# Projection of the next batch's queries and keys in twelve pieces within the attention steps

## The edit

The block between quads 0 and 1 goes. Each of its twelve pieces (four turns, eight products) is issued in one step of quad 0 (nine pieces) or quad 1 (three), behind the step's products with the values, into the bank of the maxima ring that the third of the step's maxima uses. ScalarE takes the high part between the second and third exponential of the step, VectorE the low part between the second and third reduces, and TensorE issues the second pair of maxima when the low part is done. The stores and loads of the projected queries and keys move along. The output's normalisation of the batch before moves from quad 0 to quad 2, that of batch 1's tokens from unit (0, 0) to the maxima ahead of it, `y` gets a buffer of its own, and the loop over batches is unrolled.

```diff
-        y = part_hi[:].bitcast(F32).rearrange("p a n -> p (a n)").rearrange("p (t e) -> p t e", e=E)
+        y = sb("d_y", [P, BT, E])
...
+        TURNS, PRODUCTS = 4, 8
+
+        def slot_of(unit, project, n):
+
+            if project is None:
+                return None
+            first = unit[1] * STEPS + n
+            return first if first < TURNS + PRODUCTS else None
+
+        def unit_at(u):
+            return divmod(u, QUADS)
+
+        def schedule(project_qk, project_v, attend, finish, settle):
 
             project_qk(0)
             project_v(0)
-            attend(None, (0, 0), None, None, None)
-            attend(None, (0, 1), (0, 0), None, None)
-            attend((0, 0), (0, 2), (0, 1), 1, None)
-            project_qk(1)
-
-            def turn_of_batches(b, more):
-                attend((b, 1), (b, 3), (b, 2), None, None)
-                attend((b, 2), (b + 1, 0), (b, 3), None, None)
-                attend((b, 3), (b + 1, 1), (b + 1, 0), b + 2 if more else None, None)
-                project_v(b + 1)
-                finish(b, True)
-                attend((b + 1, 0), (b + 1, 2), (b + 1, 1), None, b)
-                if more:
-                    project_qk(b + 2)
-
-            with eng.Fori(0, B - 2) as b:
-                turn_of_batches(b, True)
-            turn_of_batches(B - 2, False)
-            attend((B - 1, 1), (B - 1, 3), (B - 1, 2), None, None)
-            attend((B - 1, 2), None, (B - 1, 3), None, None)
-            attend((B - 1, 3), None, None, None, None)
+            attend(None, (0, 0), None, None, None, None)
+            attend(None, (0, 1), (0, 0), 1, None, None)
+            for u in range(QUADS * B):
+                b, quad = unit_at(u)
+                more = b < B - 1
+                if b and quad == 0:
+                    project_v(b)
+                    finish(b - 1, True)
+                attend((b, quad), unit_at(u + LAG) if u + LAG < QUADS * B else None,
+                       unit_at(u + 1) if u + 1 < QUADS * B else None,
+                       b + 2 if quad == 3 and b + 2 < B else None, b - 1 if quad == 2 and b else None,
+                       b + 1 if quad < 2 and more else None)
...
+                def attend(unit, ahead, turned, norm, settled, project):
+                    slots = [slot_of(unit, project, n) for n in range(STEPS)]
+                    products = [slot - TURNS for slot in slots if slot is not None and slot >= TURNS]
+                    for n in products if project is not None and unit[1] else []:
+                        if n < PRODUCTS - 1:
+                            store(project, n)
...
+                    for n in products:
+                        if not unit[1] or n == PRODUCTS - 1:
+                            store(project, n)
+                    if project is not None and unit[1]:
+                        for s in s_stored:
+                            sp.wait_ge(s, 64 * project + 64)
+                        load(sp, project, 0)
...
+                def turn_tokens(bank, n):
+                    g, half = n // 2, n % 2
+                    for t in range(GT):
+                        last = pe.transpose(banks[:, bank, t * P:(t + 1) * P],
+                                            xn[:, GT * g + t, half * P:(half + 1) * P], ident[:])
+                    last.then_inc(s_xt, 1)
+
+                def project_tile(bank, n):
+                    g, m, half = n // 4, n // 2 % 2, n % 2
+                    products(pe, banks[:, bank, :], [pr for kt in range(KT) for pr in split3(
+                        (w_hi[:, m, kt, half * P:(half + 1) * P], w_lo[:, m, kt, half * P:(half + 1) * P]),
+                        (xt_hi[:, g, kt, :], xt_lo[:, g, kt, :]))]).then_inc(s_qk, 1)
...
-                    if not is_first(b):
-                        pe.wait_ge(s_exp, SCORES * (4 * b - 3))
-                        pe.wait_ge(s_ctx, 2 * (4 * b - 4) + 1)
-                        pe.wait_ge(s_reduced, REDUCES * (4 * b - 1))
...
+                    def projection(n, slot):
+
+                        pe.wait_ge(s_reduced, REDUCES * mu + reduced(HEADS * n))
+                        bank = MAX_BANK + (HEADS * n + SLOTS) % BANKS
+                        if slot == 0:
+                            pe.wait_ge(s_xn, BT * (project + 1))
+                        if slot < TURNS:
+                            turn_tokens(bank, slot)
+                        else:
+                            pe.wait_ge(s_xt_lo, TURNS * (project + 1))
+                            project_tile(bank, slot - TURNS)
+
+                    def projected(slot):
+
+                        if slot < TURNS:
+                            pe.wait_ge(s_xt_lo, TURNS * project + 2 * (slot // 2) + slot % 2 + 1)
+                        else:
+                            pe.wait_ge(s_qk_lo, PRODUCTS * project + slot - TURNS + 1)
...
+                        slot = slot_of(unit, project, n)
                         for p in range(QPAIRS):
                             if unit is not None:
                                 scores(n, p)
                             if ahead is not None:
                                 if n == 2 and p == 0 and turned is not None:
                                     pe.wait_ge(s_top_rows, 4 * turned[0] + turned[1] + 1)
+                                if p == 1 and slot is not None:
+                                    projected(slot)
                                 maxima(n, p)
                             if p == 0 and unit is not None:
                                 if n:
                                     mix(n - 1)
                                 elif ends_late(quad - 1):
                                     mix(STEPS - 1, quad - 1)
+                            if p == 0 and slot is not None:
+                                projection(n, slot)
...
+                def turned_high(b, bank, n):
+                    act.wait_ge(s_xt, TURNS * b + n + 1)
+                    act.activation(xt_hi[:, n // 2, n % 2, :], banks[:, bank, :], ACT.Copy).then_inc(s_xt_hi, 1)
+
+                def projected_high(b, bank, n):
+                    act.wait_ge(s_qk, PRODUCTS * b + n + 1)
+                    if n >= RING or b:
+                        act.wait_ge(s_stored[n % RING], 64 * b + n // RING * 32)
+                    act.activation(part_hi[:, n % RING, :], banks[:, bank, :], ACT.Copy,
+                                   scale=1.0 if n // 2 % 2 else float(D) ** -0.5).then_inc(s_qk_hi, 1)
...
+                        if norm is not None:
+                            deviation(norm)
                         return
                     b, quad = unit
                     u = 4 * b + quad
                     for n in range(STEPS):
+                        slot = slot_of(unit, project, n)
                         for h in range(HEADS):
+                            if h == SLOTS and slot is not None:
+                                bank = MAX_BANK + (HEADS * n + SLOTS) % BANKS
+                                if slot < TURNS:
+                                    turned_high(project, bank, slot)
+                                else:
+                                    projected_high(project, bank, slot - TURNS)
...
+                def turned_low(b, bank, n):
+                    dve.wait_ge(s_xt_hi, TURNS * b + n + 1)
+                    dve.tensor_tensor(xt_lo[:, n // 2, n % 2, :], banks[:, bank, :],
+                                      xt_hi[:, n // 2, n % 2, :].bitcast(F32), ALU.subtract).then_inc(s_xt_lo, 1)
+
+                def projected_low(b, bank, n):
+                    dve.wait_ge(s_qk_hi, PRODUCTS * b + n + 1)
+                    dve.scalar_tensor_tensor(part_lo[:, n % RING, :], banks[:, bank, :],
+                                             1.0 if n // 2 % 2 else float(D) ** -0.5,
+                                             part_hi[:, n % RING, :].bitcast(F32), ALU.mult, ALU.subtract)\
+                       .then_inc(s_qk_lo, 1)
...
+                        slot = slot_of(unit, project, n)
                         if ahead is not None:
                             if n == 0:
                                 dve.wait_ge(s_top, mu)
                             for h in range(HEADS):
+                                if h == SLOTS and slot is not None:
+                                    bank = MAX_BANK + (HEADS * n + SLOTS) % BANKS
+                                    if slot < TURNS:
+                                        turned_low(project, bank, slot)
+                                    else:
+                                        projected_low(project, bank, slot - TURNS)
```

More of the change, by code:

```diff
@@ L1523, in ends_late @@
             return quad in (1, 2)
-        def schedule(eng, project_qk, project_v, attend, finish, settle):
+        TURNS, PRODUCTS = 4, 8
[7 more added lines that the diff above has]
+        def schedule(project_qk, project_v, attend, finish, settle):
             project_qk(0)
             project_v(0)
```

(139 more changed lines are left out.)

## The computation

```python
def _L1_attn_ref(x, Wq, Wk, Wv, Wo):
    ...
    q = (x @ Wq.T).reshape(b, s, H, HD).transpose(0, 2, 1, 3)
    k = (x @ Wk.T).reshape(b, s, H, HD).transpose(0, 2, 1, 3)
    v = (x @ Wv.T).reshape(b, s, H, HD).transpose(0, 2, 1, 3)
    scores = jnp.einsum('bhqd,bhkd->bhqk', q, k) / jnp.sqrt(jnp.float32(HD))
    ...
    scores = scores - (m * rel)[None]
    ...
    scores = jnp.where(causal_mask[None, None], scores, -jnp.inf)
    attn = jax.nn.softmax(scores, axis=-1)
    out = jnp.einsum('bhqk,bhkd->bhqd', attn, v)
    out = out.transpose(0, 2, 1, 3).reshape(b, s, d)
    return out @ Wo.T
...
x = x + _layernorm(_L1_attn_ref(_layernorm(x, axis=-1), ...), axis=-1)
```

## Where the time went without the edit

| | before |
|---|---|
| median of 3 runs | 1749.79 us (1747.08 to 1751.6) |
| profiled execution: own time, span | 1751.46 us, 1749.7 us |
| TensorE (PE) busy | 1395.5 us, 80% of the span |
| VectorE (DVE) busy | 1140.7 us, 65% |
| ScalarE (ACT) busy | 772.7 us, 44% |
| DVE reduces of the maxima, L2014, 128x512 and less | 512 of 584 ns and 256 of 482 ns |
| ACT exponentials, L1894 | 576 of 597 ns |

### Profiler output for the unedited kernel

The page is one execution under the profiler, slowest core; times in us unless marked ns, Lnnn a source line. Parts: engine busy times, 40 slices in busy tenths (PEclk is TensorE's granted clock), DMA queues, the critical chain, the costliest instruction groups (busy, mean ns, idle before and its releaser), DMA issues. The chain is left out here.

```text
span 1749.7 us, 27076 instructions
## 1 busy us (share of the span) xinstructions
PE 1395.5 (80%) x8729; PEld 958.5 (55%) x8729; DVE 1140.7 (65%) x2445; ACT 772.7 (44%) x1318; POOL 514.2 (29%) x571
## 2 busy tenths in 40 slices
PE   2888888665898899956788887888898887558997
PEld 2464546344687789954444454445444533346776
DVE  4677878683345567544877866786678582266886
ACT  2333333222454333311156655665556567455552
POOL 1341515134412455520002211221121123114664
PEclk7888878767999899976598998898889899768999
DMA  4000000008861000039425322432253200010001
GB/s 144 0 1 0 1 0 0 1 1 144 169 139 31 1 1 0 1 59 188 53 88 75 48 39 97 67 47 38 87 80 42 38 2 2 1 50 1 25 24 49
DMA packets 80666, 80.14 MB, mean 46 GB/s; under 512 B 51376, under 2 KB 66528, under 8 KB 77472
## 3 DMA queue, kind: packets, MB, share of 16 engines
q1 hardware_dynamic: 61504, 69.27, 19.6%
q10 hardware_dynamic: 17856, 8.65, 2.7%
q0 software_dynamic: 1184, 0.70, 0.6%
HBM read 56.43 MB, written 20.97 MB: 44 GB/s over the span
## 5 line engine op out<-in xcount | busy, mean ns | idle before, releaser
L1894 ACT ACTIVATE d_prob<-banks 128x512 f32<-128x512 f32 x576 | 313.2, 597 | 249.4 <-PE banks L1708 245.6
L2014 DVE TENSOR_REDUCE d_top<-banks 128x1 f32<-128x512 f32 (+3 forms) x512 | 275.6, 584 | 117.6 <-PE banks L1741 97.0
L2109 POOL TENSOR_SCALAR_AFFINE_SELECT d_prob<-d_prob 128x256 f32<-128x256 f32 (+1 forms) x320 | 116.1, 363 | 569.2 <-ACT d_prob L1894 561.6
L1708 PE MATMUL banks<-d_queries,d_keys 54*128 54x512 f32 (+3 forms) x768 | 155.9, 445 | 58.3 <-ACT d_prob L1894 45.2
L1727 PE MATMUL banks<-d_keys,d_queries 52*128 52x512 f32 (+3 forms) x768 | 157.2, 449 | 45.3 <-DVE d_top_rows L2003 13.4
L1757 PE MATMUL banks<-d_prob,d_value 128*17 128x512 f32 (+3 forms) x1536 | 170.0, 536 | 15.7 <-POOL d_prob L2109 13.5
L1708 PEld LDWEIGHTS banks<-d_queries,d_keys 54*128 54x128 f32 x768 | 70.9, 203 | 201.1 <-ACT d_prob L1894 152.8
L1727 PEld LDWEIGHTS banks<-d_keys,d_queries 52*128 52x128 f32 x768 | 76.7, 218 | 88.2 <-DVE d_top L2014 35.9
L2014 DVE TENSOR_REDUCE d_top_late<-banks 128x1 f32<-128x256 f32 (+3 forms) x256 | 112.3, 482 | 15.9 <-PE banks L1741 15.9
L1281 POOL TENSOR_TENSOR b_h_lo<-b_act_ring,b_h_hi 128x512 fp32r<-128x512 f32 x64 | 84.4, 1328 | 87.1 <-DVE b_h_hi L1264 87.1
L2441 POOL TENSOR_TENSOR f_square<-f_relu 128x512 f32<-128x512 f32 x64 | 85.4, 1360 | 78.0 <-ACT f_relu L2320 77.8
(11 more groups left out here) (356 smaller groups left out, 3455.9 us busy)
## 6 DMA issues: line engine op xcount, KB each, us to landing
d_keys<-d_scratch SPq DMA_DIRECT2D x93, 128.0 KB, 6.3
d_queries<-d_scratch SPq DMA_DIRECT2D x93, 128.0 KB, 8.0
d_scratch<-d_part_hi SPq DMA_DIRECT2D x32, 256.0 KB, 2.7
d_scratch<-d_part_lo SPq DMA_DIRECT2D x32, 256.0 KB, 2.7
c_raw_b<-in_L_ffn_fc_B_dram SPq DMA_DIRECT2D x20, 256.0 KB, 6.3
c_raw_a<-in_L_ffn_fc_A_dram SPq DMA_DIRECT2D x20, 256.0 KB, 3.7
x<-in_L_attn_x_dram SPq DMA_DIRECT2D x4, 1024.0 KB, 8.9
out_dram<-x SPq DMA_DIRECT2D x8, 512.0 KB, 2.9
```

Of the source, the lines that this page charges most:

```text
L1708: last = pe.matmul(banks[:, S_BANK + (first + slot) % BANKS, off:off + G - at], keys[rows, quad, p, kt * P:(kt + 1) * P], queries[rows, qu ...
L1894: act.activation(prob[:, n % PROBS, h, :], banks[:, S_BANK + i % BANKS, :], ACT.Exp)\
L2014: dve.tensor_reduce(out, banks[:, MAX_BANK + (HEADS * n + h) % max_ring(unit), off * P:(off + width) * P], AX_X, ALU.max, negate=True)\
L2109: pool.affine_select(out=tri, in_=tri, pattern=pattern, compare_op=ALU.is_ge, fill=0.0, base=0, channel_multiplier=-1).then_inc(s_causal, 1)
```

## Timing with the edit

Change in run time: +2.8%.

The changed kernel takes 1799.78 us, the median of 4 runs (1797.28 to 1804.25), beside 1748.43 us of the kernel before on the same chip. The ratio is 1.0277, 95% interval 1.0233 to 1.0321: slower by about 49 us.

What follows compares the result with a forecast made beforehand. The prediction took TensorE to bound the kernel, with little idle time to fill. Its terms, -50 - 12 + 84 + 2 = +24, less about 4, gave 1770 us, 8 times in 10 between 1740 and 1793.

Steps and rivals of the forecast that it cites:

- The block's price: Projection between quads 0 and 1: removing the 15.75 us block and about 1 us refilling, three batches, saves some 50 us.
- the slow stretch behind it: Behind the projection block, at granted clock 0.79: without the break, 4 us a batch credited, 12 in all.
- The price of a piece at full clock: Steps of quads 0 and 1: 2.6 us added per step with a product, 1.8 with a turn.
- 28 a batch, 84 in all: Pieces in quads 0 and 1: eight product steps and four turn steps a batch add 84 us over three batches.
- 4 for idle time that they fill: Quad 0: pieces fill idle time there, taking about 4 us off the sum.
- The rest is small: Output normalisation moved to quad 2 about even, batch 1's normalisation about 2 us more, unrolled loop zero.
- The way to the other side: Evictions overlap nearly fully; product costs 1.4 us, turn 0.6, 14 a batch; time near 1732 us; faster given 0.22.

## Review

### Why the prediction was right in direction and too small

The prediction said slower, 1770 us, and the kernel took 1799.78, above its range. The cause of the outcome: each of the 36 pieces of the projection sits in a bank that the third of the step's maxima needs, so TensorE stands for 0.7 to 1.2 us in every such step, and the standing also holds TensorE at its lower clock for part of the time. With a place of its own for the piece in the ring of banks, and nothing else changed, the kernel took 1740.92 us, 0.994 of the kernel before instead of 1.0277.

- **The block's price, right in sum.** About 50 us plus 12 for the slow stretch behind it were said to go. With the pieces back in one block and the rest of the change kept, quads 0 and 1 of batch 2 take 81.3 us. The same two quads of batch 3, which has no projection, take 62 (32.5 and 29.5 between their first exponentials): 19 a batch, 58 in all. The slow stretch wasn't the block's alone: quad 1 took 33.8 us in the kernel before, at a granted clock of 0.81, and 31.5 at 0.95 with the block still in front of it and the rest of the change made.
- **The price of a piece at full clock, right as far as the runs tell.** A product was said to lengthen a step by 2.6 us, by its 1.4 us of matmuls, 0.9 of waiting for its eviction and 0.4 behind it (as rounded they add to 2.7). In the changed kernel a step of 3.39 us takes 6.22 with a product, 2.8 more, with waits of 0.98 and 0.49. With three matmuls in front of each wait, whose results are overwritten, TensorE's clock is full in quads 0 and 1 of batch 2, and the kernel takes 1.0061 of the one before; with the pieces in one block it takes 0.9937. So at full clock the pieces cost 1.2% or 22 us more than the block as it ran, with a granted clock of 0.90 in its quad (some 9 us either way), and 80 with the block's 58. The prediction's 84, less 4 for idle time that they fill, is 80 too.
- **The failed step: "28 a batch, 84 in all".** All of it was priced from rows at full clock, and the clock came into the sum only as a credit, for the break that goes. But the pieces' own waits lower it: they cost 60 us more than the block (1.0277 against 0.9937), so 118 us with the block's 58, and not 80. The 38 us between are the clock's: that is what came back when three matmuls filled each wait, every wait kept (1.0277 to 1.0061; the intervals leave some 10 us either way). In the profiled executions quads 0 and 1 of the three batches with a projection took 305 us unfilled and 271 filled. In batch 2 the new quad 0 has a granted clock of 0.75, filled 1.00. Its clock first fell while TensorE stood a second time, for 1.21 us close behind 1.17. The Trainium skill, page "TensorE: Matmul & The Clock Gate", section "A second HAM failure mode: psum-queue depth-cycling", says that short idle times between groups of matmuls that cycle through PSUM banks can make the clock swing between its two levels; the trace agrees, with waits of about 1 us and about 30 of 61 us at half clock.
- **"The rest is small", wrong by 13 us in the kernel's favour.** The rest was put at +2. With the pieces back in a block, everything else of the change made the kernel faster, 0.9937 or 11 us. In the profiled executions quads 0 and 1 of the first three batches took 274 us before and 243 in that kernel, and quads 2, which took in the output's normalisation, 92 before and 107 in it. Which part of the change did this wasn't tried.
- **The way to the other side** was that evictions overlap and a product costs only its issue, 14 us a batch, near 1732 us. The changed kernel's order of banks rules that out, since TensorE issues the third maxima only when the bank is empty. With the piece in a bank of its own the kernel came close, 1740.92, but partly by luck: the pieces then cost as much as the block, some 58 us and not 42, a product lengthening its step by 2.1 us (5.47 against 3.39) and not by 1.4, and the 11 us of the rest made up for most of it.

The sum with what the runs showed: -11 for the rest of the change, +22 for the pieces at full clock against the block, +38 for the clock make +49, and 1799.78 is 51 above 1748.43.

### What to carry to other kernels

Work that is spread into the steps of a pipeline needs its own buffer in the ring: lent from the step's next maxima, as here, it put the eviction, about 1 us, in front of TensorE each time. The Trainium skill, page "Perfetto Trace Analysis", section "Matmuls", asks for the same, independent groups of matmuls rotating through different PSUM banks so that emptying one overlaps the next; with it done the ratio went from 1.0277 to 0.994. That only drew level with the projection in one block (0.9937): here, where TensorE had little idle time to fill (it was busy 29.64 of 32.25 us behind the block), spreading its work gained nothing by itself. Price such a wait twice, as lost time and by what it does to the granted clock, and test the second by filling the wait with matmuls that change nothing.

### What the hardware showed that was not expected

- Busy share alone did not tell the clock. In quad 0 of batch 2 TensorE counts as busy for 48.35 of 61.0 us (79%) with the shared bank, at a granted clock of 0.75, and for 36.10 of 44.9 us (80%) with a bank of its own, at 1.00. Busy time at half clock is longer for the same work, so the share hides the fall.
- Leaving out five of six matmuls in the 24 products lowered the granted clock of quad 0 of batch 2 from 0.75 to 0.63, and 27 us of work returned about 15 (in quads 0 and 1 of batch 2, 3.6 us for 9).
- Adding 108 matmuls in front of the waits made the changed kernel 2.2% faster (1.0277 to 1.0061). The half clock did not all vanish: in batch 2 quad 2, with no filling, went from 0.95 to 0.79 and from 35.4 to 40.8 us.
